# A state-space scan with its state sums one unit further back, and expert lists with most one-hot rows built on another engine

**Profile.** The page is one execution under the profiler, slowest core; times in us unless marked ns, Lnnn a source line. Parts: engine busy times, 40 slices in busy tenths (PEclk is TensorE's granted clock), DMA queues, the critical chain, the costliest instruction groups (busy, mean ns, idle before and its releaser), DMA issues. The chain is left out here.

```text
span 3114.1 us, 54954 instructions
## 1 busy us (share of the span) xinstructions
PE 2478.7 (80%) x21854; PEld 1922.4 (62%) x21854; DVE 1779.8 (57%) x4141; ACT 942.3 (30%) x1781; POOL 1163.7 (37%) x827
## 2 busy tenths in 40 slices
PE   4798888858882679897478889599973978979796
PEld 2566666646662667786435556366652877868696
DVE  2668686744535824432246766323228796968854
ACT  2665647303431022221135545222211202111010
POOL 0678787950000045443252330000001544544453
PEclk9999999989995899998779999799976989989898
DMA  2000101021001079999731110512000000000000
GB/s 95 23 28 28 42 14 55 1 72 43 1 2 41 1 267 326 310 332 230 236 98 36 52 42 2 196 45 78 7 1 1 2 2 2 2 2 2 2 2 29
DMA packets 100601, 214.14 MB, mean 69 GB/s; under 512 B 14708, under 2 KB 55928, under 8 KB 97912
## 3 DMA queue, kind: packets, MB, share of 16 engines
q1 hardware_dynamic: 78776, 151.95, 14.0%
q0 software_dynamic: 16528, 53.17, 6.1%
q10 hardware_dynamic: 5040, 5.47, 0.5%
HBM read 181.01 MB, written 29.53 MB: 68 GB/s over the span
## 5 line engine op out<-in xcount | busy, mean ns | idle before, releaser
L2607 POOL TENSOR_TENSOR pr_hot_w<-pr_hot_tile,pr_w_parts 128x512 bf16<-128x512 bf16 x192 | 324.5, 1715 | 259.8 <-DVE pr_hot_tile L2690 259.8
L541 DVE TENSOR_TENSOR_SCAN ssm_h<-ssm_dA,ps 128x1024 f32<-128x1024 f32 x128 | 290.8, 2279 | 143.0 <-PE ps L247 122.2
L516 POOL TENSOR_TENSOR ssm_h<-ssm_h,ssm_c_all 128x1024 f32<-128x1024 f32 x128 | 309.8, 2420 | 155.0 <-DVE ssm_h L541 154.8
L2154 POOL DMA_INDIRECT moe_xg<-x_rows_scratch,moe_token_row x192 | 187.6, 977 | 324.6 <-PE ps L2170 187.1
L247 PEld LDWEIGHTS ps<-ssm_diag_b,ssm_uT 128*128 128x128 f32 x2048 | 252.4, 195 | 57.2 <-issue 44.0
L2478 PE MATMUL ps<-pr_xT_old,pr_down 128*128 128x128 f32 x2048 | 251.3, 284 | 26.8 <-issue 17.3
L2478 PEld LDWEIGHTS ps<-pr_xT_old,pr_down 128*128 128x128 f32 x2048 | 244.5, 199 | 34.6 <-issue 33.6
L247 PE MATMUL ps<-ssm_diag_b,ssm_uT 128*128 128x128 f32 x2048 | 255.5, 279 | 9.7 <-DVE ssm_h L541 9.7
L2186 PE MATMUL ps<-moe_xgT,moe_weights 128*128 128x128 f32 x1536 | 200.2, 286 | 61.5 <-DMA moe_weights<-L_ffn_experts_dram 53.5
L2505 PE MATMUL ps<-pr_up,pr_act_h 128*128 128x256 f32 x1024 | 233.5, 390 | 9.4 <-DVE pr_act_h L2705 9.4
L2186 PEld LDWEIGHTS ps<-moe_xgT,moe_weights 128*128 128x128 f32 x1536 | 187.0, 199 | 73.0 <-issue 43.5
(11 more groups left out here) (335 smaller groups left out, 4426.8 us busy)
## 6 DMA issues: line engine op xcount, KB each, us to landing
moe_weights<-L_ffn_experts_dram SPq DMA_DIRECT2D x192, 384.0 KB, 5.9
y_rows_scratch<-moe_y SPq DMA_DIRECT2D x96, 256.0 KB, 6.3
ssm_c_all<-xdbl_scratch SPq DMA_DIRECT2D x16, 1024.0 KB, 4.7
ga_cT<-ctx_T_dram SPq DMA_DIRECT2D x4, 1601.0 KB, 6.4
ca_cT<-ctx_T_dram SPq DMA_DIRECT2D x4, 1601.0 KB
ca_cN<-ctx_dram SPq DMA_DIRECT2D x4, 1536.0 KB
sa_flipped<-rel_rows_scratch SPq DMA_DIRECT2D x1, 4096.0 KB, 17.0
pr_down<-L_ffn_down_T_dram POOLq DMA_DIRECT2D x1, 4096.0 KB, 24.0
```

The costliest lines, as they stand in the source:

```text
L516: pool.tensor_tensor(hs, hs, c_all[:, HS * part:HS * (part + 1), :], ALU.mult)\
L541: dve.tensor_tensor_scan(h[:, s % RING, :, :].rearrange("p s t -> p (s t)"), dA[:, s % RING, :, :].rearrange("p s t -> p (s t)"), ps[:, HS ...
L2154: pool.indirect_dma_start(xg[:, i % RX, :], None, x_rows[:, :], bass.IndirectOffsetOnAxis(ap=token_row[:, i:i + 1], axis=0))\
L2607: last = pool.tensor_tensor(hot_w[:, r % 2, part, :, :], hot_tile[:, r % 2, :, :], w_parts[:, part, q, c * CG:(c + 1) * CG].unsqueeze(2) . ...
```

**Old kernel.**

- median of 3 runs: 3109.64 us (3105.54 to 3119.89)
- the profiled execution: its own time, its span: 3115.9 us, 3114.1 us
- granted TensorE clock, mean: 0.907
- busy in the span: TensorE, VectorE, ScalarE, GpSimd: 2478.7, 1779.8, 942.3, 1163.7 us
- first and last start of the mixer's scans: 98.9 us, 653.4 us
- starts of two scans with an output projection between (both waited for L247): 426.41 us, 430.78 us
- an undisturbed unit (timeline near 430 us): `weigh`, `pair`, state sum, outer product: 2.36, 1.27, 1.02, 1.95 us
- VectorE, the two instructions of a step size (L580, L582): 0.66 us, 2.73 us
- ScalarE, eight activations of 128x128 in a row (L449), two of 128x511 (L383): 2.43 us, 1.33 us
- the lists: first and last one-hot: 1028.0 us, 1090.5 us
- the lists: the pitch of a pair of one-hots on VectorE, of a place one-hot alone: 0.49 us, 0.20 us
- the lists: TensorE starts the first token tile, VectorE is released by its end: 1032.01 us, 1036.40 us

**Reference program.**

```python
def step(h, inp):                       # the mixer, T = 512 steps, 4 batches
    dA_t, dBx_t, C_t = inp
    h = dA_t * h + dBx_t                # 512 channels x 16 states
    y_t = jnp.einsum('bds,bs->bd', h, C_t)
    return (h, y_t)
...
y = jnp.swapaxes(ys, 0, 1) + D_param * x_ssm
y = y * jax.nn.silu(z)
out = jnp.einsum('ble,de->bld', y, W_out)
...
_, topk_idx = jax.lax.top_k(masked, K)  # the router, 2048 tokens, 8 of 64 experts
```

**Patch.** In the mixer the states get a ring of five buffers (the decays keep four), and each `add_states` is issued four units behind the outer product in place of three; `finish`, which turns the sums of a channel tile into outputs, moves one slot later to match. The scratch tile `soft` is dropped and `u`, which has its shape, is used in its place, so the logarithms wait until the `u` of two tiles ago was turned.

In the list building, ScalarE builds six of the eight place one-hots of each token tile as relu(1 - |place - column|), in six Abs instructions and one Relu over all six; VectorE builds the other two and all eight tile one-hots as before.

```diff
 PARTS_D = DS // HS
 NH = DT * PARTS_D
-RING = 4
+RING_A = 4
+RING_H = 5
+SUM_LAG = 4
 
 
...
         diag_b = sb("diag_b", [P, DS, QT, P])
         c_all = sb("c_all", [P, DS, T])
-        dA = sb("dA", [P, RING, HS, T])
-        h = sb("h", [P, RING, HS, T])
+        dA = sb("dA", [P, RING_A, HS, T])
+        h = sb("h", [P, RING_H, HS, T])
         xs = sb("xs", [P, 2, DT, T])
         sz = sb("sz", [P, 2, DT, T])
...
         u = sb("u", [P, 2, T])
         uT = sb("uT", [P, DT, QT, P])
-        soft = sb("soft", [P, 2, T])
         xT = sb("xT", [P, KC, T])
         xn = sb("xn", [P, QT, D])
...
                     if part == 0 and DT * b + d >= 2:
                         pe.wait_ge(sem("y_done"), DT * b + d - 1)
-                    pe.matmul(ps[:, 4 + d % 2, :], core.ident[:, :], h[:, s % RING, 0, :],
+                    pe.matmul(ps[:, 4 + d % 2, :], core.ident[:, :], h[:, s % RING_H, 0, :],
                               start=(part == 0), stop=(part == PARTS_D - 1)).then_inc(sem("summed"), 1)
 
...
                     if live(b):
                         outer(s)
-                    if 0 <= s - 3 < B * NH:
-                        add_states(s - 3)
+                    if 0 <= s - SUM_LAG < B * NH:
+                        add_states(s - SUM_LAG)
                     if live(b) and k in (0, 1):
                         turn_u(b, 2 + k)
...
                     if part == 0:
                         act.wait_ge(sem("u_ready"), DT * b + d + 1)
-                    if s >= RING:
-                        act.wait_ge(sem("scanned"), s - RING + 1)
+                    if s >= RING_A:
+                        act.wait_ge(sem("scanned"), s - RING_A + 1)
                     for i in range(HS):
-                        last = act.activation(dA[:, s % RING, i, 1:T], dt[:, b % 2, d, 1:T], ACT.Exp,
+                        last = act.activation(dA[:, s % RING_A, i, 1:T], dt[:, b % 2, d, 1:T], ACT.Exp,
                                               scale=a_neg[:, d, HS * part + i:HS * part + i + 1])
                     last.then_inc(sem("dA_ready"), 1)
...
                     act.wait_ge(sem("dt_copied"), DT * c + f + 1)
                     if DT * c + f >= 2:
-                        act.wait_ge(sem("u_ready"), DT * c + f - 1)
-                    chain(act.activation(soft[:, f % 2, :], z, ACT.Abs))
-                    chain(act.activation(soft[:, f % 2, :], soft[:, f % 2, :], ACT.Exp, scale=-1.0))
-                    act.activation(soft[:, f % 2, :], soft[:, f % 2, :], ACT.Ln, bias=1.0)\
+                        act.wait_ge(sem("u_turned"), DT * c + f - 1)
+                    soft = u[:, f % 2, :]
+                    chain(act.activation(soft, z, ACT.Abs))
+                    chain(act.activation(soft, soft, ACT.Exp, scale=-1.0))
+                    act.activation(soft, soft, ACT.Ln, bias=1.0)\
                         .then_inc(sem("ln_ready"), 1)
 
...
                         pool.wait_ge(sem(f"c_{part // 2}_loaded"), 16 * (b + 1))
                     pool.wait_ge(sem("scanned"), s + 1)
-                    hs = h[:, s % RING, :, :]
+                    hs = h[:, s % RING_H, :, :]
                     pool.tensor_tensor(hs, hs, c_all[:, HS * part:HS * (part + 1), :], ALU.mult)\
                         .then_inc(sem("weighed"), 1)
...
 
                     pool.wait_ge(sem("weighed"), s + 1)
-                    pool.tensor_tensor(h[:, s % RING, 0, :], h[:, s % RING, 0, :], h[:, s % RING, 1, :], ALU.add)\
-                        .then_inc(sem("paired"), 1)
+                    hs = h[:, s % RING_H, :, :]
+                    pool.tensor_tensor(hs[:, 0, :], hs[:, 0, :], hs[:, 1, :], ALU.add).then_inc(sem("paired"), 1)
 
                 for s in range(B * NH + 1):
...
                     dve.wait_ge(sem("dA_ready"), s + 1)
                     dve.wait_ge(sem("dBx_ready"), s + 1)
-                    if s >= RING:
-                        dve.wait_ge(sem("summed"), s - RING + 1)
-                    dve.tensor_tensor_scan(h[:, s % RING, :, :].rearrange("p s t -> p (s t)"),
-                                           dA[:, s % RING, :, :].rearrange("p s t -> p (s t)"),
+                    if s >= RING_H:
+                        dve.wait_ge(sem("summed"), s - RING_H + 1)
+                    dve.tensor_tensor_scan(h[:, s % RING_H, :, :].rearrange("p s t -> p (s t)"),
+                                           dA[:, s % RING_A, :, :].rearrange("p s t -> p (s t)"),
                                            ps[:, HS * (s % 2):HS * (s % 2) + HS, :].rearrange("p s t -> p (s t)"),
                                            0.0, ALU.mult, ALU.add).then_inc(sem("scanned"), 1)
...
                     if DT * c + f >= 2:
                         dve.wait_ge(sem("u_turned"), DT * c + f - 1)
-                    chain(dve.scalar_tensor_tensor(out=z, in0=z, scalar=0.0, in1=soft[:, f % 2, :],
+                    chain(dve.scalar_tensor_tensor(out=z, in0=z, scalar=0.0, in1=u[:, f % 2, :],
                                                    op0=ALU.max, op1=ALU.add))
                     dve.tensor_tensor(u[:, f % 2, :], z, xs[:, c % 2, f, :], ALU.mult).then_inc(sem("u_ready"), 1)
...
                         scan(s)
                     if live(a):
-                        if k == 3:
+                        if k == 4:
                             finish(a, DT - 1)
                         if k == 9:
                             add_out(a)
-                    if live(b) and k in (11, 19, 27):
-                        finish(b, (k - 11) // 8)
+                    if live(b) and k in (12, 20, 28):
+                        finish(b, (k - 12) // 8)
                     if live(c):
                         if k == 0:
...
 RY = 4
 RC = 8
+ACT_K = 6
 
 
...
                       .then_inc(sem("bases_ready"), 1)
                     for t in range(NT):
+                        pe.wait_ge(sem("places_ready"), t + 1)
                         pe.wait_ge(sem("hot_ready"), t + 1)
                         for k in range(TOPE):
...
                                              start=(t == 0 and k == 0), stop=(t == NT - 1 and k == TOPE - 1))
                         last.then_inc(sem("placed"), 1)
+
+                @block.scalar
+                def _(act):
+
+                    def distances(t):
+                        if t >= 2:
+                            act.wait_ge(sem("placed"), t - 1)
+                        for k in range(ACT_K):
+                            last = act.activation(hot_place[:, t % 2, k, :], iota[:, 0:P], ACT.Abs, scale=-1.0,
+                                                  bias=place[:, t, k:k + 1])
+                        last.then_inc(sem("distances_ready"), 1)
+
+                    act.wait_ge(sem("place_found"), 1)
+                    for t in range(NT):
+                        distances(t)
+                        act.wait_ge(sem("distances_ready"), t + 1)
+                        hot = hot_place[:, t % 2, 0:ACT_K, :]
+                        act.activation(hot, hot, ACT.Relu, scale=-1.0, bias=1.0).then_inc(sem("places_ready"), 1)
 
                 @block.vector
...
                     dve.tensor_scalar(place_u[:, :, :], slot_row[:, :, :], P - 1, None, ALU.bitwise_and)
                     chain(dve.tensor_scalar(tile_u[:, :, :], slot_row[:, :, :], 7, None, ALU.logical_shift_right))
-                    dve.tensor_copy(place[:, :, :], place_u[:, :, :])
+                    dve.tensor_copy(place[:, :, :], place_u[:, :, :]).then_inc(sem("place_found"), 1)
                     chain(dve.tensor_copy(tile_f[:, :, :], tile_u[:, :, :]))
                     for t in range(NT):
...
                             dve.wait_ge(sem("placed"), t - 1)
                         for k in range(TOPE):
-                            dve.tensor_scalar(hot_place[:, t % 2, k, :], iota[:, 0:P], place[:, t, k:k + 1], None,
-                                              ALU.is_equal)
+                            if k >= ACT_K:
+                                dve.tensor_scalar(hot_place[:, t % 2, k, :], iota[:, 0:P], place[:, t, k:k + 1], None,
+                                                  ALU.is_equal)
                             last = dve.tensor_scalar(hot_tile[:, t % 2, k, :], iota[:, :], tile_f[:, t, k:k + 1],
                                                      token[:, t:t + 1], ALU.is_equal, ALU.mult)
```

**Outcome.** The kernel needs nearly the same time, 0.34% less.

The changed kernel took 3102.53 us (median of 20 runs, 3087.95 to 3114.16) against 3112.07 us for the kernel before (20 runs, 3098.0 to 3124.49). The ratio is 0.9966, with a 95% interval of 0.9951 to 0.9982: about 10 us faster, where 42 were forecast. The profiled execution took 3107.52 us, with a span of 3105.7 us and a mean granted clock of 0.902.

The account below looks back on a forecast made before the run. The prediction took TensorE and GpSimd as alternating limits of the scan stage, and VectorE, then ScalarE, as the lists' limit. 3110 less 28 us (scan) and 14 us (lists) gave 3068 us, range 3044 to 3093.

Parts of the forecast that it names:

- 28 us from the scan stage: Scan stage: one more unit of lag and a fifth state buffer save 28 us, under half of TensorE's 66 us of waits.
- 14 from the lists: List building: 0.85 us saved on each of 16 token tiles, 14 us in all.
- the loop's slack: Scan stage, loop from a pair back to it: 8.9 us over three units of 3.63; slack grows from 2.0 to 5.6 us.
- enough for VectorE's step sizes (0.66 + 2.73 us): Scan stage: 5.6 us of slack covers VectorE's step sizes and part of the heavy projections.
- The ceiling: Scan stage: TensorE's 66 us of waits of its state sums for the pairs bound the gain.
- the even alternation of TensorE and GpSimd: Scan stage: no engine is full; TensorE and GpSimd take turns as the limit, each idling while the other works.
- ScalarE as the limit: List building: ScalarE becomes the limit at 3.05 us a token tile, VectorE needing about 2.7 us.
- What they save comes off the end: Scan stage and lists: both stretches end in a barrier, so their 28 and 14 us come off the kernel's end.
- The way to the other side that was named: Heavier of TensorE and GpSimd holds each scan unit, late finish costs 7 us, TensorE holds lists: 3117 us; slower given 0.02.

**Why the prediction was wrong.**

- **Outcome.** It forecast 3068 us, 28 us from the scan stage and 14 from the lists, with a range of 3044 to 3093. Measured: 3102.53 against 3112.07 us. The direction was right, the size was a quarter of the forecast.
- **The main cause.** The change to the scan alone gave nothing: 3108.75 against 3109.19 us, ratio 1.0003 (0.9988 to 1.0018). VectorE's product of the gate with the outputs reads two SBUF tiles, and it can be kept out while GpSimd, which also works on SBUF tiles, runs pass after pass. With a deeper ring GpSimd has more passes ready when the product comes: the 512-column product took up to 8.65 us where 0.69 us is its time undisturbed, and 38.2 us over its 16 executions in place of 30.1. A long one holds up the next scans until the lead that the ring had built is used up, and GpSimd then waits for the scan (2.83 us behind a product of 7.57 us). With the product reading one operand from PSUM it took 691 to 692 ns in all 16 cases, the changed kernel took 3075.27 us and its scan stage 536.7 in place of 549.2 us (first to last GpSimd pass); with the same edit in the kernel before, the stage took 548.6 us. So the lag and the fifth buffer are worth 11.9 us of scan stage once the product is out of GpSimd's way, and between nothing and 6.8 us while it is not (549.2, 555.3 and 555.6 us in three profiles with the new scan code, 556.0 and 553.6 in two with the old).
- **The step that failed.** The prediction held that the loop's slack would grow from 2.0 to 5.6 us, "enough for VectorE's step sizes (0.66 + 2.73 us)", and put the scan stage's gain at 28 us. It took VectorE's durations as fixed, and more slack as a cover for them. Neither held. The slots with the step sizes took 5.55 us before and after the change: from scan to scan VectorE was busy without a gap, with the scan, 0.66 and 2.73 us, and a ring gives a busy engine no time. And the 2.73 us were a symptom: in the kernel before the same product took 0.69 us where GpSimd stood idle and 2.73 us in the loop, and the gate product between 0.69 and 5.12 us. With the operands of both products moved, the step-size slots fell to 4.11 us. Even without the gate product in its way the lag was worth 11.9 us and not 28, so the term was also too large by itself.
- **How the two engines meet.** The Trainium skill, in "SBUF — State Buffer", section "Who interferes with whom", says that a VectorE instruction with two SBUF inputs contends with a GpSimd instruction that reads SBUF, that the port pair they share is an exclusive lock, and that issue order decides which of them blocks. The traces agree: where the product was first it took 0.69 us and the weigh pass behind it 2.87 in place of 2.36 us, and where a GpSimd pass was running the product ended 0.55 us behind a pass. They show one thing on top of it: mostly the product got in behind the pass that was running, even when the next followed at once (that one then took 1.72 in place of 1.27 us), but in 2 of 16 cases before and 4 of 16 in the changed kernel it was passed over by one to four further passes. What decides between the two is not shown.
- **The ceiling was also misread.** TensorE's 66 us of waits for the pairs were taken as what bounds the gain. They did fall, to 15.2 us, and bought nothing, since TensorE's outer products waited 38.3 us for the scans instead (9.7 before) and GpSimd's 155.0 us behind the scan only went to 147.9. Of this wait some 68 us are no loss of the loop: its longest piece, 69.0 us before and 67.8 after, is the wait for the first scan, ahead of the stage. Nor was the even alternation of TensorE and GpSimd the limit everywhere: with both products off the contested path the scan stage took 513.2 us and the kernel 3048.23 us, 0.9816 of the kernel before.
- **The lists: the saving right, the limit not.** Forecast 16 x 0.85 = 14 us with ScalarE as the limit at 3.05 us a token tile; measured 14.2 (65.7 to 51.5 us). ScalarE needed 2.71 us a tile, since its pass over six rows took 0.84 us in place of 0.95 and its wait on itself hardly showed. VectorE needed 2.71 us too, and TensorE, at 2.91 us a tile, was the last by a little. That the sum came out is in part luck.
- **What the lists' saving lost on the way.** "What they save comes off the end" failed: with the lists' change alone the kernel was at 0.9975 (0.9959 to 0.9991), about 8 us less and not 14. In the last stage, which the change does not touch, VectorE's first instruction of the last two loop turns came after 19.6 to 19.7 us of idle time marked as issue in all three profiles that had the lists' change without additions on VectorE, and after 14.8 to 15.1 us in the three without it. That stage took 711.7 to 713.5 us against 706.8 to 708.1. The change takes 96 instructions away from VectorE; with 96 one-element memsets put in, the idle time was 15.0 us again, the stage 704.9 us and the kernel 3090.16 us. The kernel with both products off the path, which has 16 more VectorE copies, also had 14.9 us and 704.7 us. So what stands in VectorE's program ahead of the loop decides it, and not the earlier arrival of the work or ScalarE's part in the lists; by what mechanism the runs do not show.
- **The rest is open.** The experts' stage took 439.8 us in the profile of the changed kernel and 431.8 before. Over eight profiles it went with the granted clock of TensorE in it: 440 us at 0.94, 430 to 432 at 0.95 to 0.96, 425 at 0.96, 420 at 0.97. It went with TensorE's waits for the experts' weights as well: 59.6 us in the longest stage, 53.5 in that of the kernel before, 46.0 and 47.3 in the two shortest, with the DMA engines busy 91 to 94% of the time in all. Which of the two leads was not tried, and much of the extra gain of the edited kernels beyond their scan stage lies there.
- **The way to the other side that was named.** For the scan it forecast the right outcome, a ring that gives nothing, for a reason that holds only in part: that each unit is held by the heavier of TensorE and GpSimd. In the slots where TensorE has projections besides, the units kept their length (6.52 us at slot 22 and 6.08 at slot 23 in batch 2, in the kernel before, the changed one and the one with both products moved). Elsewhere moving two operands, with the same work on TensorE and GpSimd, shortened the stage to 513.2 us.

**What to carry to other kernels.**

Before adding depth to a ring, look at the least and the most time of each line at one shape: a line that goes from 0.69 to 5.12 us, as here, is a wait in disguise, and keeping the other engine busy can make it longer. Look also for stretches in which the engine that feeds the ring has no gap, as VectorE in the step-size slots: depth gives nothing there. Giving the VectorE product one operand in PSUM, where the sum already lay, cured it. And code taken off one engine can change a cost in a far, unchanged stage by some microseconds, so compare all stages of two profiles, not only the edited ones.

**What the runs showed of the hardware.**

- A two-SBUF product of 128x512 on VectorE took from 0.69 to 8.65 us while GpSimd's weigh passes stayed within 2.33 and 2.87 us in the kernel before and the changed one; with one operand in PSUM it took 0.691 to 0.692 us with the same passes running.
- Where a GpSimd pass held such a product up, the product ended 0.55 us after a pass had ended, whether it had waited for one pass (2.31 and 2.73 us), two (3.70 us) or four (7.57 us).
- Whether a batch meets the long product depends on small shifts: with the same scan code, slot 12 of batch 0 took 3.53 us in one kernel and 8.68 and 8.62 us in two others.
- VectorE's start after a loop turn came after 7.4 to 7.7 us of issue idle in some kernels and 9.7 to 10.0 us in others, with the same code in the loop; 96 memsets far ahead of it, 2.16 us in all, switched it back.
